# Sorted expert tiles of layer 0: queues, ring depths, the constant term and the product banks

## The diff under test

The constant term moves into `plan_sparse`: TensorE computes it after the counts, while GpSimd scatters, and VectorE scales it after the places. In `experts_sparse` the weight and row rings grow from three to five buffers and the result ring from two to three. SyncE only issues row loads; ScalarE issues the stores itself, after each of its result copies. A tile's first products wait for each PSUM bank singly, not for all four.

```diff
 def plan_sparse(nc, k, name, nt, loads):
...
         @block.tensor
...
+            pe.wait_ge(rb_ready, 1)
+            pe.wait_ge(rows_out, 16 * (E + 1))
+            for e in range(E):
+                for j in range(J):
+                    at = (e * J + j) * P
+                    pe.matmul(k.bank[0][:, 0:1], k.sp_w2[:, at:at + P], k.sp_relu_b[:, e * J + j:e * J + j + 1],
+                              start=e == 0 and j == 0, stop=False)
+            pe.matmul(k.bank[0][:, 0:1], k.b2_8[:, :], k.ones8[:, :], start=False, stop=True).then_inc(base_done, 1)
...
             dve.tensor_copy(k.sp_slot, slot).then_inc(places_ready, 1)
+            dve.wait_ge(base_done, 1)
+            dve.tensor_scalar(k.sp_base, k.bank[0][:, 0:1], k.gates[:, 4:5], None, ALU.mult)
...
 def experts_sparse(nc, k, name, nt):
...
-    NW, NX = 3, 3
+    NW, NX = 5, 5
...
-    y_out = [k.sem(f"{name}_y_out{i}") for i in range(2)]
+    NY = 3
+    y_out = [k.sem(f"{name}_y_out{i}") for i in range(NY)]
...
-    ys = [carve(SH * P) for _ in range(2)]
+    ys = [carve(SH * P) for _ in range(NY)]
...
         @block.sync
...
-            def save(t):
-                sp.wait_ge(y_ready, t + 1)
-                sp.dma_start(rows_of(k.sp_y_d, t), halves(ys[t % 2])).then_inc(y_out[t % 2], 16)
-            for t in range(nt):
-                load(t)
-                if t >= 2:
-                    save(t - 2)
-            save(nt - 2)
-            save(nt - 1)
+            for t in range(nt):
                 if t >= NX:
                     sp.wait_ge(tr_done, t - NX + 1)
                 sp.dma_start(halves(xs[t % NX]), rows_of(k.sp_x_d, t)).then_inc(x_in[t % NX], 16)
...
         @block.tensor
...
             def first(t):
                 pe.wait_ge(w_in[t % NW], 16 * (t // NW + 1))
                 pe.wait_ge(x_ready, t + 1)
-                if t >= 1:
-                    pe.wait_ge(h_ready, J * t)
                 for j in range(J):
+                    if t >= 1:
+                        pe.wait_ge(h_ready, J * (t - 1) + j + 1)
                     pe.matmul(H[j][:, 0:TS], wt[t % NW][:, j * P:(j + 1) * P], xt[t % 2], start=True, stop=True).then_inc(h_done, 1)
...
-            for e in range(E):
-                for j in range(J):
-                    at = (e * J + j) * P
-                    pe.matmul(C[:, 0:1], k.sp_w2[:, at:at + P], k.sp_relu_b[:, e * J + j:e * J + j + 1],
-                              start=e == 0 and j == 0, stop=False)
-            pe.matmul(C[:, 0:1], k.b2_8[:, :], k.ones8[:, :], start=False, stop=True).then_inc(c_done, 1)
...
         @block.vector
...
-            dve.wait_ge(c_done, 1)
-            dve.tensor_scalar(k.sp_base, C[:, 0:1], k.gates[:, 4:5], None, ALU.mult).then_inc(c_ready, 1)
...
         @block.scalar
...
             def copy_y(t):
                 act.wait_ge(y_done, t + 1)
-                if t >= 2:
-                    act.wait_ge(y_out[t % 2], 16 * (t // 2))
-                act.activation(ys[t % 2], Y[t % 2][:, 0:SH * P], ACT.Copy).then_inc(y_ready, 1)
+                if t >= NY:
+                    act.wait_ge(y_out[t % NY], 16 * (t // NY))
+                act.activation(ys[t % NY], Y[t % 2][:, 0:SH * P], ACT.Copy).then_inc(y_ready, 1)
+                act.wait_ge(y_ready, t + 1)
+                act.dma_start(rows_of(k.sp_y_d, t), halves(ys[t % NY])).then_inc(y_out[t % NY], 16)
```

More of the change, by code:

```diff
@@ L1738, in plan_sparse @@
     (logits, upper_ready, iota_done, turned, stored_copy, hot_ready, counted, small, places_ready, scattered, rb_ready,
-     rows_out) = (
+     rows_out, base_done) = (
         k.sem(f"{name}_{n}") for n in (
             "logits", "upper", "iota", "turned", "copied", "hot", "counted", "small", "places", "scattered", "rb",
-            "rows_out"))
+            "rows_out", "base"))
     carve = sparse_layout(k, nt)
@@ L1869, in experts_sparse @@
 def experts_sparse(nc, k, name, nt):
-    (tr_done, x_ready, h_done, h_ready, y_done, y_ready, c_done, c_ready, bias_ready) = (
-        k.sem(f"{name}_{n}") for n in ("tr", "x_ready", "h_done", "h_ready", "y_done", "y_ready", "c_done", "c_ready", "bias"))
+    (tr_done, x_ready, h_done, h_ready, y_done, y_ready, bias_ready) = (
+        k.sem(f"{name}_{n}") for n in ("tr", "x_ready", "h_done", "h_ready", "y_done", "y_ready", "bias"))
     carve = sparse_layout(k, nt)
-    NW, NX = 3, 3
+    NW, NX = 5, 5
     w_in = [k.sem(f"{name}_w_in{i}") for i in range(NW)]
     x_in = [k.sem(f"{name}_x_in{i}") for i in range(NX)]
-    y_out = [k.sem(f"{name}_y_out{i}") for i in range(2)]
+    NY = 3
+    y_out = [k.sem(f"{name}_y_out{i}") for i in range(NY)]
     W = 2 * J * P + J
@@ L1882, in experts_sparse, with rows_of, halves @@
     ht = [carve(J * TS).rearrange("p (j t) -> p j t", j=J) for _ in range(2)]
-    ys = [carve(SH * P) for _ in range(2)]
+    ys = [carve(SH * P) for _ in range(NY)]
     bias = [carve(2 * J) for _ in range(2)]
-    X, H, Y, C = k.bank[0], k.bank[1:5], k.bank[5:7], k.bank[7]
+    X, H, Y = k.bank[0], k.bank[1:5], k.bank[5:7]
+    def rows_of(dram, t):
+        return dram[t * TS:(t + 1) * TS, :].rearrange("(s p) d -> p s d", s=SH)
+    def halves(tile):
+        return tile.rearrange("p (s d) -> p s d", s=SH)
     with nc.Block() as block:
@@ L1910, in load @@
                 sp.dma_start(halves(xs[t % NX]), rows_of(k.sp_x_d, t)).then_inc(x_in[t % NX], 16)
-            def save(t):
-                sp.wait_ge(y_ready, t + 1)
-                sp.dma_start(rows_of(k.sp_y_d, t), halves(ys[t % 2])).then_inc(y_out[t % 2], 16)
-            for t in range(nt):
-                load(t)
-                if t >= 2:
-                    save(t - 2)
-            save(nt - 2)
-            save(nt - 1)
-            for i in range(2):
-                sp.wait_ge(y_out[i], 16 * len(range(i, nt, 2)))
+            for i in range(NY):
+                sp.wait_ge(y_out[i], 16 * len(range(i, nt, NY)))
         @block.tensor
```

## The program it belongs to

```python
def _L0_ffn_ref(x, W1, b1, W2, b2, Wr, br):
    routing_probs = jax.nn.softmax(x @ Wr + br, axis=-1)
    indices = jnp.argmax(routing_probs, axis=-1)
    out = jnp.zeros_like(x)
    for i in range(8):
        mask = (indices == i).astype(x.dtype)[..., None]
        h = jax.nn.relu((x * mask) @ W1[i] + b1[i])    # 128 -> 512
        out = out + (h @ W2[i] + b2[i])                # 512 -> 128
    return out
x = x + jnp.tanh(g_ffn[0]) * _L0_ffn_ref(_layernorm(x), ...)
```

## The kernel as it stood

| | before |
|---|---|
| median of 3 runs | 3686.24 us (3686.03 to 3691.11) |
| profiled execution: its time | 3694.03 us |
| profiled execution: its span | 3692.3 us |
| mean granted TensorE clock | 0.923 |
| busy PE, DVE, ACT, POOL | 87%, 61%, 59%, 15% |

### One profiled run, no edit

The page is one execution under the profiler, slowest core; times in us unless marked ns, Lnnn a source line. Parts: engine busy times, 40 slices in busy tenths (PEclk is TensorE's granted clock), DMA queues, the critical chain, the costliest instruction groups (busy, mean ns, idle before and its releaser), DMA issues. The chain is left out here.

```text
span 3692.3 us, 73975 instructions
## 1 busy us (share of the span) xinstructions
PE 3194.7 (87%) x25690; PEld 2524.4 (68%) x25690; DVE 2258.1 (61%) x4197; ACT 2181.3 (59%) x5916; POOL 565.8 (15%) x828
## 2 busy tenths in 40 slices
PE   7999983664885799699999999999899998879998
PEld 5888863552663455488888678888688886467776
DVE  4777761221665354387777677777466665477776
ACT  4777761002463344365555567777677777669997
POOL 2222113014010011100100012222122220010000
PEclk8999995776895899799999999999999999889999
DMA  6000002221320422100000000000000000000000
GB/s 153 9 0 0 0 0 68 77 89 48 97 78 10 115 60 53 29 9 9 18 9 1 6 2 0 0 0 0 1 0 0 0 0 1 1 18 12 12 6 23
DMA packets 121641, 93.32 MB, mean 25 GB/s; under 512 B 43448, under 2 KB 102784, under 8 KB 121472
## 3 DMA queue, kind: packets, MB, share of 16 engines
q1 hardware_dynamic: 116112, 74.75, 7.8%
q0 software_dynamic: 5360, 16.31, 1.4%
HBM read 63.99 MB, written 31.23 MB: 26 GB/s over the span
## 5 line engine op out<-in xcount | busy, mean ns | idle before, releaser
L1653 DVE TENSOR_TENSOR f_h_lo<-f_h,f_h_hi 128x512 fp32r<-128x512 f32 x576 | 409.3, 714 | 112.5 <-ACT f_h_hi L1608 110.6
L1507 PE MATMUL score<-f_x_hi,f_w_hi 128*128 (+1 forms) x832 | 352.1, 423 | 14.2 <-DVE f_x_lo L1626 14.2
L1509 PE MATMUL score<-f_x_lo,f_w_hi 128*128 (+1 forms) x832 | 327.5, 394 | 0.0
L1508 PE MATMUL score<-f_x_hi,f_w_lo 128*128 (+1 forms) x832 | 326.1, 392 | 0.0
L1598 ACT ACTIVATE f_silu<-score 128x512 f32<-128x512 f32 x256 | 153.3, 599 | 221.5 <-PE score L1509 221.5
L748 ACT ACTIVATE work_layer<-work_layer 128x128 f32<-128x128 f32 x512 | 199.1, 396 | 123.2 <-DVE work_layer L694 123.2
L748 ACT ACTIVATE work_attention<-work_attention 128x128 f32<-128x128 f32 x512 | 199.0, 396 | 122.0 <-DVE work_attention L694 122.0
L1075 DVE TENSOR_REDUCE work_layers<-score 128x4 f32<-128x512 f32 x256 | 165.1, 688 | 137.6 <-PE score L989 137.4
L1647 DVE TENSOR_TENSOR f_h<-score,f_silu 128x512 f32<-128x512 f32 x256 | 176.5, 690 | 113.7 <-PE score L1509 111.7
L748 ACT ACTIVATE work_attention<-score,work_attention 128x128 f32<-128x128 f32 x512 | 183.3, 387 | 98.2 <-DVE work_attention L694 98.2
L675 DVE COPY work_attention<-bank 128x512 f32<-128x512 f32 x128 | 88.5, 692 | 234.7 <-PE bank L597 234.7
(11 more groups left out here) (384 smaller groups left out, 8060.6 us busy)
## 6 DMA issues: line engine op xcount, KB each, us to landing
qk_rows<-work_layers SPq DMA_DIRECT2D x16, 512.0 KB, 4.7
work_layers<-qk_rows SPq DMA_DIRECT2D x128, 64.0 KB
o_rows<-work_layers SPq DMA_DIRECT2D x128, 64.0 KB
work_layers<-o_rows SPq DMA_DIRECT2D x32, 256.0 KB, 3.2
raw_experts<-in_L_ffn_We SPq DMA_DIRECT2D x16, 256.0 KB, 2.9
token_rows<-expert_rows SPq DMA_DIRECT2D x23, 128.0 KB, 2.0
work_layers<-token_rows SPq DMA_DIRECT2D x23, 128.0 KB, 4.3
result_rows<-work_layers SPq DMA_DIRECT2D x23, 128.0 KB, 1.9
```

The source lines that it names most:

```text
L1507: pe.matmul(bank, wh[:, at:at + P], hi, start=first, stop=False)
L1508: pe.matmul(bank, wl[:, at:at + P], hi, start=False, stop=False)
L1509: return pe.matmul(bank, wh[:, at:at + P], lo, start=False, stop=last)
L1653: dve.tensor_tensor(slot(hl, j), slot(h, j % NH), slot(hh, j).bitcast(F32), ALU.subtract).then_inc(lo_ready, 1)
```

## On the chip

Faster: a run takes 3.1% less time than it did.

| | before | after |
|---|---|---|
| median | 3686.14 us (4 runs, 3685.50 to 3691.11) | 3574.23 us (4 runs, 3573.58 to 3575.89) |
| profiled execution: its span | 3692.3 us | 3571.7 us |
| mean granted TensorE clock | 0.923 | 0.936 |

The ratio is 0.9694 (95% interval 0.9677 to 0.9711): 112 us less, 3.1% faster.

What follows compares the result with a forecast made beforehand. The prediction took TensorE to set the pace, waiting for rows, with no engine full. It summed 88 us from the loop and 7 from the start to 95 off 3686, and predicted 3592 us, range 3576 to 3618.

Steps and rivals of the forecast that it cites:

- The mechanism: Layer 0's 23 sorted tiles: TensorE sets the pace but waits for rows, as SyncE's loads stand behind stores awaiting ScalarE's copy.
- I estimate 4.3 us per tile with small waits: Loop of 20 tiles in layer 0: from 8.7 us per tile, with 3.96 us of TensorE work left; 88 us saved.
- the start: Before the first tile: the constant's 13.78 us of matmuls move under the scatters; tiles begin at 642, not 649: 7 us.
- the tail: End of layer 0's tile stage, after the loop: forecast to stay as it is, with no saving counted.
- The first slow-clock tiles stay as they are: First tiles of the stage, before the 20-tile loop: forecast unchanged, with no saving counted.
- The clock's level: TensorE's clock in the tile loop: 0.79 before, should be near full with fewer gaps.
- the price named for a clock that stays: Tile loop, if the clock stayed at 0.79: tiles would cost 5.0 us and the saving be 14 us smaller.
- DMA: Tile loop: DMA carries the faster pace, its share going from 0.28 to about 0.55.
- The way to a slower end: Tile loop: gathers share DMA engines and hold up each tile; above 9 us per tile, about 3698 us; slower 0.01.

## Looking back

### Why the prediction missed its range by 1.8 us

The main cause of the 112 us is that row loads no longer stand behind stores in one queue. With only the stores moved to ScalarE's queue, the kernel before went from 3687.05 to 3599.01 us, 88.0 us less; with only the deeper rings it took 3679.59 us, 7.5 us less. Weight buffers (15 us) and the constant's new place (9.5 us) make the rest.

- **The mechanism was right.** The prediction said that TensorE set the pace but waited for rows, since on SyncE each load stood behind a store that waited for ScalarE's copy. TensorE's 63.9 us of waits for rows in the loop fell to none, and they did so with the stores moved alone as well.
- **The failed step: "I estimate 4.3 us per tile with small waits", and so 88 us.** This is the term of the loop over 20 tiles. Measured: 3.73 us per tile, 74.68 us for the 20 tiles, and 99.9 us saved from 8.73 us per tile. The term was too small by 12 us. Two things were wrong in it. The 3.96 us for TensorE's work was the time from one tile's transposes to the end of its last product by W1. In the kernel after, the next transposes start at 647.80 us, before those products end at 647.96, and in a full pipeline only the distance from start to start counts, 3.73 us. And 0.34 us of waits were added, where the kernel after has none: VectorE and ScalarE both wait for TensorE there (VectorE was busy for 2.2 us per tile before, where about 2.5 was taken). With 3.73 us the sum would have been 3686 - 100 - 7 = 3579 us, inside the range. The four misses, 11.9 us here, 2.4 at the start, 2.3 in the first two tiles and 0.7 in the tail, make up the 17 us between the sum of 3591 us and the result.
- **The start: 7 us forecast, 9.4 measured.** This is the term for the constant's matmuls, which no longer come ahead of the first tile. The prediction set the old start of the first transposes (649) against the new start of the first products (642), two different events. From products to products it would have said 650.6 - 641.7 = 8.9. The first gather of weights was also in use 5.4 us after its issue (632.16 to 637.54), where the estimate took the median of three, 5.9. With the constant put back alone the changed kernel took 3583.71 us, 9.5 us more.
- **"The first slow-clock tiles stay as they are"** missed by 2.3 us. The granted clock rose from 0.50 to 1.00 about 4.4 us after the first products began and not 9.5 (in the kernel before it was 0.50 up to 660.1 us). The runs don't tie this to the change: these two tiles took 7.9, 8.0, 8.5, 8.5, 8.6, 10.4, 10.9 and 10.9 us in the eight kernels profiled, and the two of 10.9 were the kernel before and the changed kernel with the constant put back, but the kernel before with the stores moved alone, or with the rings deeper alone, also has the constant ahead of the tiles, and took 8.0 and 8.6. What sets the moment is open.
- **The clock's level was right, its price was not.** "Near full" was 1.00, from 0.80, and of the 99.9 us 63.9 are the waiting itself and about 31 the clock. The latter is an estimate: TensorE was busy for 36.0 us less, and of these 20 x 0.23 = 4.6 us are the overlap between tiles (3.96 against 3.73 us). The fast tile that the forecast started from was already at the high clock, so the sum had this in. But the price named for a clock that stays, 5.0 us per tile and 14 us, was 3.96 / 0.79, with the mean clock of the whole stretch. Before the change the matmuls of a tile took 5.53 us, so by the same estimate the clock that stays would have cost (5.53 - 3.96) x 20 = 31 us and not 14. The mean over a stretch that is a third waiting is not the clock under its matmuls.
- **DMA was right:** a share of about 0.55 was forecast, 0.62 came, and nothing slowed. The way to a slower end, gathers that hold up every tile, didn't come about; with three weight buffers they do hold up about every second tile, and a tile then costs 4.5 us on average. The time named for it, 3698 us, doesn't follow from the 9 us per tile beside it: with 9 us and the 7 us of the start the sum is 3686 + 5 - 7 = 3684.
- **The parts, from the runs.** The stores on their own queue took 88.0 us off. From there to the changed kernel are 24.8 us: 9.5 for the constant, and 15.3 for the weight ring by its loop (90.00 us with three buffers and the queues split, 74.68 with five); putting the changed kernel's weight ring alone back to three buffers cost 20 us, 15.2 of them in the loop. Three row buffers instead of five (3575.59 us) and one wait for four banks (3574.36 us) make no difference that shows against 3574.23 us. The prediction counted on five row buffers as well as five weight buffers; those of the rows gave nothing that shows.

The Trainium skill bears on the queue, in DMA: Bandwidth & Descriptors, "Issuing engines are not separate DMA queues": transfers started from ScalarE, SyncE and GpSimd share the same 16 DMA engines, and starting them from several engines saves only the sequencer's time for starting them. Here the measurement goes further. Issuing a store and a load took the queue 0.36 and 0.47 us, 16.6 us over 20 tiles, and the split gave 88.0 us: what it removed was a wait in the order of the program, where a load could not be issued before the store ahead of it, which waited for a result.

### What to carry to other kernels

A load that is ready to go must not stand in a queue behind a store that waits for the end of the pipeline: look at what the transfer ahead of it waits for before making rings deeper, since deeper rings alone gave 7.5 us here and the queue alone 88. Once the queue is free, size each ring by its own latency: with 3.7 us of work per tile, weights that come 4.3 us after issue and whose buffer is freed by the last use needed more than three, and rows at 3.0 us whose buffer is freed by the transposes did not. To forecast a loop that becomes full on one engine, take start-to-start distances of that engine's work at the full clock, and add no waits without a row that shows one.

### What the runs showed of the hardware

Waiting cost more than its own time. With gaps of about 3.2 us per tile (63.9 us in 20 tiles) the mean granted clock of the loop was 0.80, and the same matmuls took 5.53 us per tile. At 1.00 they took 3.96 us behind such a gap and 3.73 us without one. With gaps of 0.6 us per tile on average and 1.8 us at most (stores on their own queue alone) it was 1.00. The Trainium skill describes this in TensorE: Matmul & The Clock Gate, "HAM oscillation — how this bites in real kernels": waits for DMA between short bursts of matmuls take the clock from 2.4 to 1.2 GHz again and again, which costs time on top of the waits. By that rule, the trace agrees: about 31 us (an estimate, 36.0 us of busy time less 4.6 of lost overlap) came on top of 63.9.

A row load landed later in the queue that it shared with stores: 4.4 us at the median with one queue, at 91 GB/s in all, and 3.0 us in a queue of its own, at 187 GB/s. Both queues had 128 KB transfers only. With the rings alone deeper and the queue still shared it was 4.4 us again. Two things were close to it there, the store issued 0.41 us ahead and a 0.5 MB gather of weights issued 0.58 us ahead; in the kernel after, the gather is issued 1.7 us ahead (653.98 and 655.68 us). What makes the 1.4 us is open, and no gain is counted on it: once the loads run ahead, TensorE waits for none.

The constant's 64 passes of one column took 13.78 us at a granted clock of 0.50 (1.2 GHz) when they followed 55 us of idle time, and 10.01 us where they followed other matmuls, in a stretch at 0.66. In the first place TensorE was busy for 13.9 of 14.0 us (635 to 649), and the clock stayed at 0.50 throughout.
